# Split-fp32r scores, and two of eight maximum subtractions by accumulating DMA, in a two-layer graph attention kernel

**Trace summary.** How to read it: one execution, slowest core, us unless ns; L and a number is a source line. 1 busy time by engine, 2 the same in 40 slices (tenths; PEclk the granted TensorE clock), 3 DMA queues, 4 the chain that set the end, 5 groups by cost and what they waited for, 6 DMA issues and landing times.

```text
span 1974.9 us, 21088 instructions
## 1 busy us (share of the span) xinstructions
PE 1799.0 (91%) x7082; PEld 546.2 (28%) x7082; DVE 1613.0 (82%) x2113; ACT 1062.2 (54%) x1199; POOL 1492.0 (76%) x723
## 2 busy tenths in 40 slices
PE   3995599999999999999999999999999999886874
PEld 3774122222222222222222222222222222221221
DVE  2557798899989998889888998899889888666654
ACT  3100066666666666666666666666666556333232
POOL 0214199899989988899989998999889878555464
PEclk7997799999999999999999999999999999988887
DMA  7001001111111111111111111101111012211111
GB/s 154 1 16 23 26 28 39 44 39 41 37 44 44 39 33 43 46 38 34 33 57 37 34 38 49 39 33 44 43 40 39 33 49 65 69 33 38 43 38 33
DMA packets 85233, 81.62 MB, mean 41 GB/s; under 512 B 58818, under 2 KB 61442, under 8 KB 85124
## 3 DMA queue, kind: packets, MB, share of 16 engines
q1 hardware_dynamic: 73748, 76.88, 12.8%
q10 hardware_dynamic: 11376, 3.38, 1.1%
HBM read 73.11 MB, written 7.11 MB: 41 GB/s over the span
## 4 chain that ended last, share of the span: by engine, by line
PE 79%; DVE 5%; issue 2%; POOL 1%; ACT 1%; DMA 1%; SPq 0%; POOLq 0%; DVEq 0%; ACTq 0%
PE scores L791 29%; PE mixed L817 28%; PE scores L797 7%; PE small L776 3%; PE small L835 3%; PE extra L849 3%; PE extra L821 2%; PE small L856 1%; DVE recip_b L1071 1%; POOL ring L1008 1%; DVE junk L1143 1%; DVE ring L1147 1%; DMA max_b<-max_scratch 0%; ACT ring L927 0%; PE small L849 0%
## 5 line engine op out<-in xcount | busy, mean ns | idle before, releaser
L1008 POOL TENSOR_TENSOR ring<-ring,max_b 128x1024 f32<-128x1024 f32 x576 | 1349.7, 2381 | 199.9 <-DMA max_b<-max_scratch 199.4
L1143 DVE CUSTOM_DVE_ANT_0 junk<-scores,graph 128x1024 bf16<-128x1024 f32 x576 | 703.0, 1220 | 225.5 <-PE scores L791 125.1
L1147 DVE SCALAR_TENSOR_TENSOR ring<-scores,graph_turned 128x1024 f32<-128x1024 f32 x576 | 702.8, 1220 | 0.0
L817 PE MATMUL mixed<-ring,x_rows 128*64 128x512 f32 x2304 | 630.5, 626 | 61.3 <-DVE mixed_n L1076 43.0
L791 PE MATMUL scores<-x_turned,y 64*128 64x512 f32 x2304 | 648.5, 640 | 11.2 <-DVE ring L1147 10.1
L927 ACT ACTIVATE ring<-ring 128x1024 f32<-128x1024 f32 x288 | 302.3, 1050 | 223.2 <-POOL ring L1008 223.1
L791 PEld LDWEIGHTS scores<-x_turned,y 64*128 64x128 f32 x2304 | 180.0, 186 | 447.7 <-issue 327.1
L932 ACT ACTIVATE ring<-ring 128x1024 f32<-128x1024 f32 x288 | 300.2, 1043 | 0.0
L935 ACT ACTIVATE ring<-ring 128x1024 f32<-128x1024 f32 x288 | 300.2, 1042 | 0.0
L817 PEld LDWEIGHTS mixed<-ring,x_rows 128*64 128x64 f32 x2304 | 115.8, 136 | 424.5 <-issue 269.6
L797 PE MATMUL scores<-mask,far 128*128 128x512 fp8e4 x576 | 175.2, 386 | 0.0
(11 more groups left out here) (133 smaller groups left out, 902.5 us busy)
## 6 DMA issues: line engine op xcount, KB each, us to landing
max_b<-max_scratch SPq DMA_DIRECT2D x72, 512.0 KB, 3.7
recip_b<-recip_scratch SPq DMA_DIRECT2D x128, 128.0 KB, 2.9
graph<-in_adj SPq DMA_DIRECT2D x8, 512.0 KB, 8.8
y<-h_scratch SPq DMA_DIRECT2D x32, 128.0 KB, 3.1
x<-in_x ACTq DMA_DIRECT2D x8, 256.0 KB, 5.3
x_scratch<-rows SPq DMA_DIRECT2D x8, 256.0 KB, 2.5
x_rows<-x_scratch SPq DMA_DIRECT2D x16, 128.0 KB, 2.5
sum_scratch<-mixed_s SPq DMA_DIRECT2D x128, 2.0 KB
```

Source lines behind the costliest of these rows:

```text
L817: last = nc.tensor.matmul(mixed[part(a), :], x_rows[:, n % 4, t % (NT // 2), t // (NT // 2)], place(g)[:, half(a)], start=(t == 0), stop=( ...
L1008: nc.gpsimd.tensor_tensor(place(g), place(g), max_b[:, j % 2], ALU.subtract).then_inc(s_sub, 1)
L1143: nc.vector.tensor_tensor_reduce(out=junk[:], in0=scores[:, g % 2], in1=graph[:, t], scale=1.0, scalar=LOWEST, op0=ALU.mult, op1=ALU.max, ...
L1147: nc.vector.scalar_tensor_tensor(out=place(g), in0=scores[:, g % 2], scalar=TINY, in1=turned[:, t], op0=ALU.add, op1=ALU.mult).then_inc(s_ ...
```

**Old kernel.**

- time, median of 3 runs: 1976.78 us (1974.48 to 1979.73)
- the profiled execution: 1976.66 us, span 1974.9 us
- TensorE busy: 1799.0 us (91%)
- VectorE busy: 1613.0 us (82%)
- GpSimd busy: 1492.0 us (76%)
- ScalarE busy: 1062.2 us (54%)
- mean granted TensorE clock: 0.959

**Reference program.**

```python
def gat_layer(x, graph, W, b):
    h = x @ W
    s = jnp.einsum('bnd,bmd->bnm', h, h) * graph
    s = jnp.where(s == 0.0, NEG_INF, s)
    a = jax.nn.softmax(s, axis=2)
    return jnp.einsum('bnm,bmd->bnd', a, h) + b
heads = jax.vmap(lambda W, b: gat_layer(flow_x, graph, W, b))(Wh, bh)
H, B, N, D = heads.shape
cat = jnp.moveaxis(heads, 0, 2).reshape(B, N, H * D)
x = jax.nn.leaky_relu(cat, negative_slope=0.01)
out = gat_layer(x, graph, W_out, b_out)
return jax.nn.leaky_relu(out, negative_slope=0.01)
```

**Patch.** x, the table `m_table` and `y` are each split into a high part in fp32r and the rest. The two parts of x are stacked on the partitions by four DMAs a batch (`x_pair`). A tile's scores of a head job are then `y_high` times the stacked x (128 rows) and `y_low` times the high x (64 rows, two side by side), all in fp32r. `y` is projected twice: the second time the high part is subtracted on TensorE, which leaves the rest in PSUM. The last-layer jobs keep fp32 scores. The mask product is made for every fourth tile in place of every second, and the magnitude on ScalarE is taken for the other three of four. The maxima are stored negated, and of each job's eight subtractions tiles 6 and 7 are done by DMAs that add `max_b` into the ring, issued on GpSimd ahead of the job's first subtraction. To make room, `mixed_n` goes (the division by the sum is done in place), `max_rows` has one buffer, and some tiles share memory with others.

```diff
+MASKED = 4
+BY_DMA = 2
...
+            def stack_x(n):
+
+                sp.wait_ge(s_xh, n + 1)
+                sp.wait_ge(s_xl, n + 1)
+                if n >= 2:
+                    sp.wait_ge(s_sc, NT * job_after(n - 2))
+                for a in range(2):
+                    sp.dma_start(x_pair[part(0), n % 2, half(a)].bitcast(F32), x_high[part(a), n % 2].bitcast(F32)
+                                 ).then_inc(s_xp[n % 2], 16)
+                    sp.dma_start(x_pair[part(1), n % 2, half(a)].bitcast(F32), x_low[part(a)].bitcast(F32)
+                                 ).then_inc(s_xp[n % 2], 16)
...
+                wait(sp, s_sub, (NT - BY_DMA) * (j - 1))
+                for k in range(BY_DMA):
+                    wait(sp, s_dsub[k], 16 * (j - 1))
...
+            def project(j, last_too):
+
+                n = group(j)
+                for a in range(2):
+                    nc.tensor.matmul(small[:, a], m_hi[:, j % H].rearrange("p k c -> p (k c)"),
+                                     x_pair[:, n % 2, half(a)], start=True, stop=False)
+                for a in range(2):
+                    last = nc.tensor.matmul(small[:, a], m_lo[part(a), j % H].rearrange("p k c -> p (k c)"),
+                                            x_high[part(a), n % 2], start=False, stop=last_too)
+                return last
...
+                project(j, True).then_inc(s_yp, 1)
+
+            def y_rest(j):
+
+                pe.wait_ge(s_neg, 1)
+                pe.wait_ge(s_yh, j + 1)
+                project(j, False)
                 for a in range(2):
-                    last = nc.tensor.matmul(small[:, a], m_table[part(a), j % H].rearrange("p k c -> p (k c)"),
-                                            x_turned[part(a), n % 2], start=True, stop=True)
-                last.then_inc(s_yp, 1)
+                    last = nc.tensor.matmul(small[:, a], minus[:], y_high[:, j % 2, half(a)], start=False, stop=True)
+                last.then_inc(s_yr, 1)
...
-                for a in range(2):
-                    last = nc.tensor.matmul(scores[:, g % 2, half(a)], y[part(a), j % 2, t * P:(t + 1) * P],
-                                            x_turned[part(a), n % 2], start=True, stop=(t % 2 == 1))
-                if t % 2 == 0:
+                masked = t % MASKED == 0
+                columns = slice(t * P, (t + 1) * P)
+                if j < HEADS:
+                    for a in range(2):
+                        nc.tensor.matmul(scores[:, g % 2, half(a)], y_high[:, j % 2, columns],
+                                         x_pair[:, n % 2, half(a)], start=True, stop=False)
+                else:
+                    for a in range(2):
+                        last = nc.tensor.matmul(scores[:, g % 2, half(a)], y[part(a), j % 2, columns],
+                                                x_turned[part(a), n % 2, 0:BANK], start=True, stop=not masked)
+                if masked:
                     pe.wait_ge(s_far, 1)
                     pe.wait_ge(s_mask, 1)
                     for a in range(2):
-                        last = nc.tensor.matmul(scores[:, g % 2, half(a)], far[:], mask[:, t // 2, half(a)],
-                                                start=False, stop=True)
...
+                if j < HEADS:
+                    for a in range(2):
+                        last = nc.tensor.matmul(scores[:, g % 2, half(a)], y_low[part(a), j % 2, columns],
+                                                x_high[part(a), n % 2], start=False, stop=True)
...
             def y_copy(j):
 
                 act.wait_ge(s_yp, j + 1)
                 wait(act, s_sc, NT * (j - 1))
-                nc.scalar.activation(y[:, j % 2], small[:].rearrange("p a n -> p (a n)"), ACT.Copy).then_inc(s_yc, 1)
+                nc.scalar.activation(y_high[:, j % 2], small[:].rearrange("p a n -> p (a n)"), ACT.Copy).then_inc(s_yh, 1)
+
+            def y_low_copy(j):
+
+                act.wait_ge(s_yr, j + 1)
+                nc.scalar.activation(y_low[:, j % 2], small[:].rearrange("p a n -> p (a n)"), ACT.Copy).then_inc(s_yc, 1)
...
-                act.wait_ge(s_sub, g + 1)
+                if by_dma(g) >= 0:
+                    act.wait_ge(s_dsub[by_dma(g)], 16 * (g // NT + 1))
+                else:
+                    act.wait_ge(s_sub, shifted(g))
                 nc.scalar.activation(place(g), place(g), ACT.Abs).then_inc(s_abs, 1)
 
             def exp_tile(g):
-                if g % 2 == 0:
-                    act.wait_ge(s_sub, g + 1)
+                if g % MASKED == 0:
+                    act.wait_ge(s_sub, shifted(g))
                     nc.scalar.activation(place(g), place(g), ACT.Exp).then_inc(s_exp, 1)
                 else:
-                    act.wait_ge(s_abs, (g + 1) // 2)
+                    act.wait_ge(s_abs, g - g // MASKED)
                     nc.scalar.activation(place(g), place(g), ACT.Exp, scale=-1.0).then_inc(s_exp, 1)
...
-                nc.scalar.activation(max_rows[0:NT, j % 2], small[0:NT, 1, 0:P], ACT.Copy).then_inc(s_mr, 1)
+                wait(act, s_mst, 16 * j)
+                nc.scalar.activation(max_rows[0:NT], small[0:NT, 1, 0:P], ACT.Copy,
+                                     scale=-1.0).then_inc(s_mr, 1)
...
+            def shift_by_dma(j):
+
+                pool.wait_ge(s_mxb[j % 2], 16 * (j // 2 + 1))
+                for k in range(BY_DMA):
+                    g = NT * j + NT - BY_DMA + k
+                    pool.wait_ge(s_b, g + 1)
+                    wait(pool, s_dsub[k], 16 * j)
+                    pool.dma_start(place(g), max_b[:, j % 2], accum_op=ALU.add).then_inc(s_dsub[k], 16)
...
             def shift_tile(g):
 
                 j = g // NT
                 pool.wait_ge(s_b, g + 1)
                 if g % NT == 0:
                     pool.wait_ge(s_mxb[j % 2], 16 * (j // 2 + 1))
-                nc.gpsimd.tensor_tensor(place(g), place(g), max_b[:, j % 2], ALU.subtract).then_inc(s_sub, 1)
+                nc.gpsimd.tensor_tensor(place(g), place(g), max_b[:, j % 2], ALU.add).then_inc(s_sub, 1)
...
-                nc.gpsimd.tensor_tensor(mixed_n[:], mixed_s[:, q % 2], recip_b[:], ALU.mult).then_inc(s_norm, 1)
+                nc.gpsimd.tensor_tensor(mixed_s[:, q % 2], mixed_s[:, q % 2], recip_b[:], ALU.mult).then_inc(s_norm, 1)
...
-                    shift_tile(g - LAG_SUB)
+                    if (g - LAG_SUB) % NT == 0:
+                        shift_by_dma((g - LAG_SUB) // NT)
+                    if by_dma(g - LAG_SUB) < 0:
+                        shift_tile(g - LAG_SUB)
...
+            def x_rest(n):
+
+                dve.wait_ge(s_xh, n + 1)
+                if n >= 2:
+                    dve.wait_ge(s_hst, 16 * (n - 1))
+                if n >= 1:
+                    dve.wait_ge(s_xp[(n - 1) % 2], 64 * ((n - 1) // 2 + 1))
+                nc.vector.tensor_tensor(x_low[:], extra[:], x_high[:, n % 2].bitcast(F32), ALU.subtract).then_inc(s_xl, 1)
...
-                    for k in range(NT // 2):
-                        nc.vector.tensor_scalar(mask[:, k], graph[:, 2 * k], 0.0, None, ALU.is_equal,
+                    for k in range(NT // MASKED):
+                        nc.vector.tensor_scalar(mask[:, k], graph[:, MASKED * k], 0.0, None, ALU.is_equal,
```

More of the change, by code:

```diff
@@ L77, in program @@
         w_head = mem.new("w_head", [P, H, D])
-        m_table = mem.new("m_table", [P, H, 2, C])
+        m_table, m_table_at = mem.here("m_table", [P, H, 2, C])
+        m_lo = mem.at(m_table_at, "m_lo", [P, H, 2, C], F32R)
         w_last, w_last_at = mem.here("w_last", [P, H, C])
@@ L385, in turn_graph @@
                 part = turned[:, :, cols]
-                for k, value in enumerate((NEAR_ONE, LARGE)):
-                    nc.vector.tensor_scalar(part[:, k::2], adj_hi[:, k::2, cols].bitcast(F32), 0.0, value, ALU.is_equal,
+                every = part.rearrange("p (a k) n -> p a k n", k=MASKED)
+                source = adj_hi[:, :, cols].bitcast(F32).rearrange("p (a k) n -> p a k n", k=MASKED)
+                for some, value in ((slice(0, 1), NEAR_ONE), (slice(1, MASKED), LARGE)):
+                    nc.vector.tensor_scalar(every[:, :, some], source[:, :, some], 0.0, value, ALU.is_equal,
                                             ALU.mult).then_inc(s_gz, 1)
@@ L525, in attention @@
     B, N, C, H, D, NT = (env[k] for k in ("B", "N", "C", "H", "D", "NT"))
-    graph, turned, w_head, m_table, w_last, ident, ones, out_bias, general, x1_dram = (
-        env[k] for k in ("graph", "turned", "w_head", "m_table", "w_last", "ident",
+    graph, turned, w_head, m_table, m_lo, w_last, ident, ones, out_bias, general, x1_dram = (
+        env[k] for k in ("graph", "turned", "w_head", "m_table", "m_lo", "w_last", "ident",
                          "ones", "out_bias", "general", "x1_dram"))
@@ L548, in attention @@
         ring = mem.new("ring", [P, RING, N])
[L549 to L552, removed]
+        m_hi = mem.new("m_hi", [P, H, 2, C], F32R)
```

(114 more changed lines are left out.)

9 lines of the change are left out of this document (4 added, 5 removed).

**Estimate beforehand.** TensorE was taken to bound the head jobs, then VectorE: 1.4 us less in each of some 63 jobs, 88 us, less about 8 us for a longer start, gives 80 us. Forecast 1895 us, range 1850 to 1950.

**Outcome.** Run time went up by 5.7%.

The kernel with the change takes 2089.72 us (median of 4 runs, 2082.77 to 2097.27); the kernel before, on the same chip, 1976.80 us. The ratio is 1.0571, with a 95% interval of 1.0531 to 1.0611: slower by 113 us. The profiled execution has a span of 2080.6 us against 1974.9.

The account below looks back on a forecast made before the run.

Parts of the forecast that it names:

- The bound: In the 64 head jobs TensorE is the bound, busy for the whole 500 us stretch at a granted clock of 1.00.
- The size of the fp32r scores: A head-job tile's scores on TensorE go from 1.13 us to about 0.75 us, 3.0 us a job less.
- The other terms of TensorE's list: Per head job, mask products 1.0 us less and projection about 0.9 us more; TensorE then needs some 19 us.
- The halved mask products: In TensorE's head jobs, two mask products go, 1.0 us a job less.
- The second projection: In TensorE's head jobs, projecting y a second time adds about 0.9 us a job.
- VectorE as the next bound: In the head jobs VectorE becomes the bound: 19.9 us a job at best, 20.7 with leftover waits for scores.
- The start: Ahead of the head jobs, stacked x and split tables make the start about 8 us longer.
- The DMAs: In the head jobs GpSimd loses two subtractions of 2.38 us and issues two DMAs; a like 512 KB transfer lands in 3.7 us.
- The sentence on the other side: In head jobs, late DMAs or their issue delaying the first subtraction add 3 us a job, about 2070 us; slower: 0.09.

**Why the prediction was wrong.**

- **The bound.** The prediction took TensorE for the bound of the head jobs, and the runs agree for the kernel before and for the split by itself: with all eight subtractions back on GpSimd, TensorE is busy for all of a 500 us stretch and the job lasts as long as its list, 22.72 us against 22.12. In the whole change a chain through GpSimd and ScalarE took its place, at 23.57 us.
- **The size of the fp32r scores: the step that failed first.** The prediction put a tile's scores at 0.75 us in place of 1.13, three passes 0.22 to 0.25 us apart as in the prologue, 3.0 us less a job. (The 1.13 is busy time, which overlaps the next group; by the starts it was 1.06.) On the timeline the new scores hold TensorE for 1.10 us. Over a whole job, from start to start, the split by itself has 8.40 us of scores, the kernel before 8.36. The distance in the prologue, 0.227 us, is that of a row of matmuls of one shape. Here the 128-row matmuls, the two 64-row ones and the mix with 64 columns take turns. The two 128-row ones come 0.34 and 0.33 us apart; the two 64-row ones run side by side but hold TensorE for 0.43 us. Two things show that it is the change of shape. A run with all four fp32r matmuls on 128 rows still took 1.13 us a tile: 0.23 us apart inside, and 0.10 us more at either end. And in the changed kernel itself, on the one tile of a job where matmuls of the same shape stand before and behind, the same two matmuls come 0.23 and 0.23 us apart. The weight loads show where the time goes: among equals the next load starts some 0.23 us ahead of its matmul and runs under the one before; behind a change of shape it starts with its matmul.
- **The other terms of TensorE's list.** The halved mask products were right: 2.14 us a job became 1.07. The second projection was put at 0.9 us more; the projections went from 0.98 to 2.75 us. So the list grew by 0.6 us where 3.1 us less were forecast, and that is about 38 us in 63 jobs.
- **VectorE as the next bound.** The forecast job of 20.7 us stood on VectorE's 19.9 us of work. It was never reached: VectorE is busy 19.8 of 23.6 us a job. (GpSimd's work before, put at 19.8, is 19.9 by the same row.)
- **The start.** About 8 us more were forecast; the first scores begin at 227.06 us in place of 217.47, and the first maxima are copied 11 us later.
- **The DMAs: the second step that failed.** The change's other half was to cost nothing, because GpSimd loses two subtractions of 2.38 us. It does, and is idle for longer; but it was not idle where it counted. After the maxima come, the first tiles of the job are the late ones: TensorE mixes them fourteen tiles behind the scores, and the next scores stand behind the mix in its list. The change took work from the job's last two tiles, which had time, and put the issue of 1.2 to 1.3 us ahead of the first. The 1 MB also travels at the same time as the reciprocals' spread (5.3 us to landing in place of 2.9), for which GpSimd waits before the third subtraction: that one starts 9.7 us after the maxima in place of 6.0. With the two DMAs alone, added to the kernel before, it takes 2025.33 us; with the same DMAs issued after the fourth subtraction it takes 1976.93, no change.
- **The sentence on the other side** (the issue holds the first subtraction up, or the DMAs land late, and ScalarE, TensorE and VectorE wait in turn: 3 us more a job, 2070 us) named the path and came within 20 us of 2089.72, but in part by luck: it is 3 us a job over a gain that did not exist, and 63 times 3 us on the forecast 1895 would be 2084. It was given too small a chance: GpSimd's wait of 199.4 us for the maxima, in the profile before, said that this was the place not to put work.

The main cause of the 113 us is thus twofold. The split lengthens TensorE's list and the start: by itself, with no DMAs, it takes 2032.09 us (+55), and the whole change with its DMAs issued after the fourth subtraction takes 2034.52 us (+59), with TensorE busy throughout. The place of the DMAs makes the chain from the maxima to the mix longer than that list: issued ahead of the first subtraction, the same kernel takes 2089.72 us, the other 55. In the whole change the chain is what holds: with 3.4 us a job of TensorE's work left out the job fell from 23.57 to 23.45 us only (2073.28 us, one run). So even the 3.1 us a job that were forecast for TensorE would hardly have been seen with the DMAs where they were.

The Trainium skill, "DMA: Bandwidth & Descriptors", section "Issuing engines are not separate DMA queues", says that DMAs of whatever engine run on the same 16 DMA engines and interleave. The trace agrees: a load issued by SyncE took 5.3 us beside two issued by GpSimd, and 2.9 us when they came later.

Two things stay open. How much of the second half is the issue ahead of the first subtraction and how much the late reciprocals was not tried singly. In the whole change the trace points to the reciprocals: the chain that ended last goes through the third subtraction in 44 of 49 jobs, which stands behind the division, and the second part of the reciprocals lands 8.4 us after the maxima (before 4.2), when the first two subtractions are through even with the issue ahead of them. And why the chain gives 23.5 us a job with the split and 22.8 without it wasn't isolated; ScalarE's longer list (17.5 against 14.6 us a job) is in that chain, and the change also moves ScalarE's copies of y and of the mixed rows ahead of the magnitudes in its list, which the diff as shown leaves out, but this is argued only.

**What to carry to other kernels.**

Price a matmul by the distance of the starts in a stretch with the same mix of shapes, not by its rate among its equals: where shapes take turns, 0.10 us on either side of each change ate all that fp32r promised here. Work taken from an engine is worth something only if it is taken from the tiles that are late; look at which instruction of the engine waits and what follows it, and put new issues behind the urgent ones. A large transfer issued at the moment when small ones are under way delayed them here (5.3 us to landing in place of 2.9), and a move of a few instructions gave all of that back.

**What the runs showed of the hardware.**

- Fp32r matmuls on 128 rows start 0.227 us apart in the prologue at a granted clock of 1.00, and 0.23 us apart between matmuls of the same shape in the head jobs, at 1.00 too; the first behind a change of shape and the last ahead of one take 0.33 to 0.34 us. Two fp32 matmuls side by side on 64 rows each and two fp32r on 64 rows: 1.06 and 0.43 us for 512 columns each, with a change of shape at both ends.
- The Trainium skill, "TensorE: Matmul & The Clock Gate", section "The mechanism", has a weight load overlap a matmul in flight only where the row group differs, and also names a background weight buffer. In the prologue a load on 128 rows begins at 130.184 us, while the matmul that began at 130.181 on the same 128 rows runs, and the next matmul starts at 130.407: loads do overlap on the same rows there. Loads of another shape did not overlap here.
- Two accumulating DMAs of 512 KB from SBUF to SBUF, issued one behind the other, land 6.1 to 6.4 us after their issue by the median (issued later, 4.6 us for the first and 6.5 for the second; beside the reciprocals, 5.1 and 7.5). One spread of the same size from DRAM takes 3.6 to 3.7 us. The issue takes GpSimd about 0.6 us (two delay the next subtraction by 1.2 to 1.3 us). Subtractions on GpSimd beside them keep their 2.33 to 2.36 us.
